# Second attention layer of a three-layer decoder: a group's value products and both rounds of ones products in one run, dense pieces in six places a group, output product in four units

## The chip, the cores and the metric

The kernel runs on one core of one Trainium2 chip. The metric is device time in microseconds (us) of one execution, as the median of the runs shown. PE is the matmul engine (TensorE; PEld are its weight loads), DVE the vector engine, ACT the scalar engine, POOL is GpSimd, SP issues DMAs. PSUM is the memory that matmuls write, in eight banks; SBUF is the working memory. "Clock" is TensorE's granted clock: 1.00 is 2.4 GHz, 0.50 is 1.2 GHz.

## The reference

The decoder has three parts: an int8-like self-attention, a cross-attention, and a block with a router and experts. The change touches the cross-attention alone, which for each of 16 batch items is, with 16 heads of 32 columns:

```
q = x @ Wq + bq          # x: 224 rows of 512
k = ctx @ Wk + bk        # ctx: 750 rows of 512
v = ctx @ Wv + bv
A = softmax(q @ k.T / sqrt(32))          # per head, 224 x 750
out = (A @ v).reshape(224, 512) @ We + be
x = layernorm(x + out)
```

## The kernel before

**Stages.** The program runs its layers one after the other. The second layer is one loop over 16 batch items (`b`), written out in full; each has four groups (`g`) of four heads. All five engines run their own instruction streams and meet by semaphores that count: `x2_rfr` (a maximum was taken), `x2_exp`, `x2_kmv`, `x2_qmv`, `x2_vmv`, `x2_clo` (a piece of k, q, v, or of the transposed input has left PSUM), `x2_omm`/`x2_ord` (output product made, read), `x2_ps` (POOL added exponentials).

**One group on PE.** The four heads of a group use banks 0 to 3. These banks take, in turn, the scores for a row maximum (`row_max`, four of them, for the *next* group) and the transposed scores for the exponentials (`scores`, three "steps" t of 250 keys, for this group). So these alternate strictly: maximum 0, scores 0, maximum 1, scores 1, maximum 2, scores 2, maximum 3. Scores t wait until DVE has reduced maximum t (`x2_rfr`); maximum t+1 waits until ACT has taken the exponential of scores t (`x2_exp`). After maximum 0 stand two small transposes, unit M, which need the group's maxima combined (`x2_nmx`, three small DVE instructions in `combine`).

**Value and ones products.** `values(u, g, t)` multiplies the exponentials of step t with v. `sums(n, g, r)` multiplies exponentials that POOL has added with ones, in two rounds r, which gives the softmax's divisors. Both write to bank 6 or 7. DVE then divides in `attend`. The value products of step t stand right behind the piece that follows maximum t+1; round 0 behind the value products of the last step; round 1 in the next group, ahead of its scores 0.

**Dense pieces.** Everything else on PE is cut into units, and these are spread as cover over the waits of the alternation: C (transposes of 125 rows of ctx, or of 112 rows of x, eight units), Q (four units, 224 columns), K (eight, 376 columns), VV (twelve, 256 columns, called V below), O (output product of the item before, two units of 512 columns). Except Q3, K6 and K7, they work for the next item, and O works for the item before. The table `WINDOWS[g]` says which units stand where: entry 0 behind maximum 0 and M, entry 2t+1 behind scores t, entry 2t+2 behind maximum t+1; here "slot 0" to "slot 6".

**Their banks.** Dense units and M take banks 4 and 5 in turn, in the order in which they stand, so a unit waits until the unit two places before it has left its bank (`earlier_in_bank`, `emptied`). V leaves by an ACT copy alone. C, Q and K leave by an ACT copy (the high part) and then by a DVE subtraction (the rest); O by a DVE addition.

**Order on DVE.** In `body`, for each group: reduce maximum 0, empty slot 0, divide for the group before; then for each t: empty slot 2t+1, reduce maximum t+1, empty slot 2t+2; at the end combine.

Of the kernel before, what the change touches and what calls it, by code (L numbers as in the profile page):

```python
# [27 lines left out]
HALF = NS // 2  # L28
# [66 lines left out]
def decoder_kernel(nc, a, out):  # L95
# [4 lines left out]
    with ctx:  # L100
# [1055 lines left out]
        with ExitStack() as st:  # L1156
# [48 lines left out]
        DV2 = D // 2  # L1205
        WINDOWS = (
            (((Q, 3),), ((K, 6),), ((K, 7),), ((O, 0),), ((C, 0), (C, 1)), ((O, 1),), ((C, 2), (C, 3))),
            (((C, 4), (C, 5)), ((K, 0),), ((C, 6), (C, 7)), ((K, 1),), ((VV, 0),), ((VV, 1), (VV, 2)), ((Q, 0),)),
            (((Q, 1),), ((K, 2),), ((VV, 3),), ((K, 3),), ((VV, 4),), ((VV, 5),), ((VV, 6),)),
            (((Q, 2),), ((K, 4),), ((VV, 7),), ((K, 5),), ((VV, 8),), ((VV, 9), (VV, 10)), ((VV, 11),)),  # L1210
# [26 lines left out]
        def earlier_in_bank(unit, first, last):  # L1237

            at = ORDER.index(unit) - 2
            while at >= 0 and not present(ORDER[at], first, last):  # L1240
                at -= 2
            if at >= 0:
                return ORDER[at], 0
            if first:
                return None, 0
            at = len(ORDER) + ORDER.index(unit) - 2 - 2 * (ORDER.index(unit) // 2)
            return ORDER[at], 1

        with phase("x2", "c", "x", "y0", "y1", "yb", "cmm", "chi", "clo", "qmm", "qhi", "qmv", "kmm", "khi", "kmv", "vmm", "vmv", "rmm", "rfr", "nmx", "tmm", "tmv",
# [38 lines left out]
            def _(sp):  # L1288
# [9 lines left out]
                def store(b, u):  # L1298
                    sp.wait_ge(o_read, b * 2 + 2)
                    fence(sp)  # L1300
                    sp.dma_start(r2_d[bass.ts(b, NS), :].rearrange("(t p) d -> p t d", p=HALF), y2[:, u, :, :]).then_inc(r2_out, 16)
# [44 lines left out]
            def _(pe):  # L1346
# [8 lines left out]
                def unit(kind, i, at, b, u):  # L1355
# [23 lines left out]
                    elif kind == K:  # L1379
                        pe.wait_ge(c_rest, b * NC2 + (MT if i % 2 else -(-HC // MC)))  # L1380
                        cols = slice(i // 2 * P, (i // 2 + 1) * P)
                        keys = slice((i % 2) * HC, (i % 2 + 1) * HC)
                        three(psum[:, at, 0:HC], lambda k: Wh["k"][:, k, cols], lambda k: Wl["k"][:, k, cols],
                              lambda k: ctxT_h[:, k, keys], lambda k: ctxT_l[:, k, keys]).then_inc(k_mm, 1)
                    elif kind == VV:
                        pe.wait_ge(c_rest, b * NC2 + (i // 2 + 1))
                        keys, cols = slice(i // 2 * MC, (i // 2 + 1) * MC), slice(i % 2 * DV2, (i % 2 + 1) * DV2)
                        three(psum[0:MC, at, 0:DV2], lambda k: ctxT_h[:, k, keys], lambda k: ctxT_l[:, k, keys],
                              lambda k: Wh["v"][:, k, cols], lambda k: Wl["v"][:, k, cols]).then_inc(v_mm, 1)
                    else:  # L1390
                        pe.wait_ge(attended, b * NG2 + NG2 + 2)
                        for g in range(NG2):
                            last = PE.matmul(psum[0:HALF, at, :], o2T[:, g, i * HALF:(i + 1) * HALF], We[:, g, :], start=(g == 0), stop=(g == NG2 - 1))
                        last.then_inc(o_mm, 1)

                def emptied(kind, i, b):
# [11 lines left out]
                    else:  # L1408
                        pe.wait_ge(o_read, b * 2 + (i + 1))
# [52 lines left out]
                def body(b, u, first, last):  # L1462
                    b_next, b_before = b + 1, b - 1 if not first else None
                    for g in range(NG2):
# [42 lines left out]
                        if not (first and g == 0):  # L1507
                            sums(n - 1, (g - 1) % NG2, 1)
                        for t in range(TP):
# [3 lines left out]
                            slot(2 * t + 2)  # L1513
                            next_values(t)
# [14 lines left out]
                def final():  # L1529
                    sums(NB * NG2 - 1, NG2 - 1, 1)  # L1530
                    for i in range(2):
                        if i == 0:
                            pe.wait_ge(o_read, 2 * NB - 2)
                            pe.wait_ge(t_moved, NB * NG2)
                        unit(O, i, 4 + i, NB - 1, 1)
# [3 lines left out]
            def _(act):  # L1539
# [19 lines left out]
                def body(b, u, first, last):  # L1559
                    for g in range(NG2):  # L1560
# [8 lines left out]
                        for t in range(TP):  # L1569
# [5 lines left out]
                            slot(2 * t + 2)  # L1575
# [7 lines left out]
            def _(dve):  # L1583
                PER = 4

                def unit(kind, i, at, b, u):
# [13 lines left out]
                    elif kind == O:  # L1600
                        if i == 0:
                            dve.wait_ge(y_ready, b + 1)
                        dve.wait_ge(o_mm, b * 2 + (i + 1))
                        V.tensor_tensor(y2[:, u, i, :], psum[0:HALF, at, :], y2[:, u, i, :], ALU.add).then_inc(o_read, 1)
# [18 lines left out]
                def body(b, u, first, last):  # L1623
                    for g in range(NG2):
# [4 lines left out]
                        def slot(i):  # L1629
                            for what in WINDOWS[g][i]:  # L1630
# [4 lines left out]
                        slot(0)  # L1635
# [5 lines left out]
                        for t in range(TP):  # L1641
                            slot(2 * t + 1)
                            if more:
                                reduce_max(n + 1, t + 1)
                            slot(2 * t + 2)
                        if more:
                            combine(n + 1, ch)
# [12 lines left out]
                def final():  # L1660
                    dve.wait_ge(attended, NB * NG2 + 1)
                    attend(NB * NG2 - 1, NG2 - 1, Chain(dve, dch, (NB * NG2 - 1) * 3 + 3))
                    for i in range(2):
                        unit(O, i, 4 + i, NB - 1, 1)
# [960 lines left out]
```

## Time and profile before

| what | value |
|---|---|
| median of 3 runs | 4358.63 us (4355.87 to 4361.25) |
| span of the profiled execution, first to last instruction | 4348.3 us |
| PE busy | 3429.6 us (79%) |
| weight loads (PEld) busy | 2482.9 us (57%) |
| DVE busy | 2546.7 us (59%) |
| ACT busy | 1685.4 us (39%) |
| POOL busy | 795.3 us (18%) |
| mean granted clock | 0.874 |

The span is the time from the first to the last profiled instruction of one execution; a run's time also holds what lies before and after it. That execution's own run time isn't listed; its span lies 10.3 us under the median of the runs. Busy shares are means over stages that have different limits, and a matmul's end is modelled, so for PE the start times of consecutive blocks say more than its busy share.

### The profile page before, as it was taken

Reading aid. Unit: us, or ns where it says so; the run is one execution under the profiler, and the core shown is the slowest. Engines: PE = TensorE matmul, PEld = TensorE weight load, DVE = VectorE, ACT = ScalarE, POOL = GpSimd, SP = SyncE. Lnnn points to the kernel's source line nnn. Section 1 sums busy time; section 2 is a strip of 40 time slices with the busy share of each in tenths; the row PEclk is TensorE's granted clock in tenths of the full one; section 3 lists DMA queues with packets and bytes.
Section 4 is the critical chain, followed back from the end, with each engine's and each line's share of the span. In section 5 each row is a group of like instructions: output and inputs, shape, how many; then the busy total and the mean of one; then the engine's idle time right before and its main releaser. Section 6 shows DMA issues by size and latency. Waiting matters only on the chain. (4 is left out here: it accounts for less than half of the span.)

```text
span 4348.3 us, 76007 instructions
## 1 busy us (share of the span) xinstructions
PE 3429.6 (79%) x30617; PEld 2482.9 (57%) x30658; DVE 2546.7 (59%) x3800; ACT 1685.4 (39%) x3064; POOL 795.3 (18%) x454
## 2 busy tenths in 40 slices
PE   0887731139584899999999999977995199999994
PEld 0343321126334777777777777744553199999993
DVE  8679878879983555555455555536875133333333
ACT  2222279978412333333333433322221133333332
POOL 0000000000000333333433334330000511111110
PEclk9999865555596999999999999978997599999997
DMA  3400032223123001110001110003200433333325
GB/s 150 179 1 1 30 102 80 79 78 95 45 99 124 20 29 33 48 32 29 28 28 33 35 45 28 10 5 87 48 21 20 168 98 101 82 92 86 82 43 149
DMA packets 140159, 276.40 MB, mean 64 GB/s; under 512 B 43464, under 2 KB 43464, under 8 KB 135776
## 3 DMA queue, kind: packets, MB, share of 16 engines
q1 hardware_dynamic: 124208, 239.60, 17.5%
q0 software_dynamic: 14592, 30.44, 4.0%
q8 instruction: 234, 3.83, 0.4%
q10 hardware_dynamic: 1072, 2.10, 0.2%
q14 instruction: 53, 0.43, 0.0%
HBM read 158.02 MB, written 102.23 MB: 60 GB/s over the span
## 5 line engine op out<-in xcount | busy, mean ns | idle before, releaser
L1608 DVE TENSOR_REDUCE arena<-psum 112x4 f32<-112x1504 f32 x256 | 440.1, 1719 | 303.0 <-PE psum L1429 302.6
L1573 ACT ACTIVATE arena<-psum 125x1792 f32<-125x1792 f32 x192 | 320.2, 1668 | 289.4 <-PE psum L1443 289.4
L1337 POOL TENSOR_TENSOR arena<-arena 125x896 f32<-125x896 f32 x128 | 269.7, 2107 | 681.6 <-ACT arena L1573 681.6
L1342 POOL TENSOR_TENSOR arena<-arena 125x896 f32<-125x896 f32 x128 | 269.3, 2104 | 292.6 <-ACT arena L1573 287.6
L802 ACT ACTIVATE arena<-arena,scales 112x224 bf16<-112x224 int8 x512 | 286.0, 559 | 35.6 <-DVEq L787 35.5
L717 PE MATMUL psum<-arena 64*112 64x224 bf16 x512 | 63.6, 401 | 274.6 <-DVEq L786 261.7
L2518 DVE TENSOR_TENSOR gelu_T_rest<-arena,gelu_T_high 128x384 fp32r<-128x384 f32 (+1 forms) x192 | 104.5, 547 | 269.2 <-ACT gelu_T_high L2464 269.2
L2379 PE MATMUL psum<-tokens_T_high,w_high 128*128 128x384 f32 (+1 forms) x768 | 255.5, 333 | 1.6 <-DVE tokens_T_rest L2493 1.6
L2381 PE MATMUL psum<-tokens_T_high,w_rest 128*128 128x384 f32 (+1 forms) x768 | 254.8, 332 | 0.0
L2380 PE MATMUL psum<-tokens_T_rest,w_high 128*128 128x384 f32 (+1 forms) x768 | 254.6, 332 | 0.0
L2357 POOL DMA_INDIRECT x_plus_h_rows<-arena x72 | 114.6, 1592 | 731.6 <-DVE arena L2528 727.3
L1598 DVE SCALAR_TENSOR_TENSOR k_T_rest<-psum,arena,k_T_high 128x376 fp32r<-128x376 f32 x128 | 77.9, 609 | 287.1 <-ACT k_T_high L1554 287.1
L1350 PE MATMUL psum<-Wv_high,ctx_T_high 128*125 128x256 f32 x768 | 231.3, 301 | 0.0
L2459 ACT ACTIVATE arena<-psum 128x384 f32<-128x384 f32 (+1 forms) x192 | 92.5, 482 | 353.6 <-PE psum L2381 352.7
L2379 PE MATMUL psum<-w_high,gelu_T_high 128*128 128x512 f32 (+1 forms) x576 | 228.7, 397 | 0.0
L2381 PE MATMUL psum<-w_high,gelu_T_rest 128*128 128x512 f32 (+1 forms) x576 | 224.9, 390 | 0.0
L2380 PE MATMUL psum<-w_rest,gelu_T_high 128*128 128x512 f32 (+1 forms) x576 | 224.4, 390 | 0.0
L1351 PE MATMUL psum<-Wv_rest,ctx_T_high 128*125 128x256 f32 x768 | 215.5, 281 | 0.0
L1352 PE MATMUL psum<-Wv_high,ctx_T_rest 128*125 128x256 f32 x768 | 215.4, 280 | 0.0
L717 PEld LDWEIGHTS psum<-arena 64*112 64x112 bf16 x512 | 40.9, 200 | 297.4 <-DVEq L786 284.1
L1451 PE MATMUL psum<-arena 125*32 125x224 f32 x3072 | 190.9, 367 | 5.4 <-ACT arena L1573 5.4
L1350 PE MATMUL psum<-ctx_T_high,Wk_high 128*128 128x376 f32 x512 | 184.1, 360 | 0.0
(362 smaller groups left out, 8738.8 us busy)
## 6 DMA issues: line engine op xcount, KB each, us to landing
arena<-L_ffn_moe_w SPq DMA_DIRECT2D x16, 2048.0 KB, 11.0
arena<-ctx SPq DMA_DIRECT2D x16, 1500.0 KB
rows_by_slot<-arena SPq DMA_DIRECT2D x1, 18200.0 KB, 52.1
arena<-x SPq DMA_DIRECT2D x14, 1024.0 KB, 13.4
arena<-arena SPq DMA_DIRECT2D x16, 896.0 KB, 7.0
arena<-x_after_attn SPq DMA_DIRECT2D x32, 448.0 KB, 16.3
dots_ints<-arena SPq DMA_DIRECT2D x16, 784.0 KB, 4.8
arena<-dots_ints SPq DMA_DIRECT2D x16, 784.0 KB, 5.6
```

Of the source, the lines that this page charges most:

```text
L802: last = S.activation(junk[:, hg % 2, j, :], d8[:, u, h, (j % 2) * NS:(j % 2 + 1) * NS], ACT.Exp, bias=col("lowest")[0:HALF], scale=col("m ...
L1337: G.tensor_tensor(some_exps[:, r, :, :], prob[:, t, :, 0:NS], prob[:, t, :, NS:2 * NS], ALU.add).then_inc(paired, 1)
L1342: G.tensor_tensor(some_exps[:, 0, :, :], some_exps[:, 0, :, :], prob[:, 1, :, s * NS:(s + 1) * NS], ALU.add).then_inc(paired, 1)
L1350: PE.matmul(to, wh(k), xh(k), start=(k == 0), stop=False)
L1351: PE.matmul(to, wh(k), xl(k), start=False, stop=False)
L1352: last = PE.matmul(to, wl(k), xh(k), start=False, stop=(k == KC - 1))
L1451: last = PE.matmul(psum[DH2 * j:DH2 * (j + 1), 6 + g % 2, 0:NS], vR[:, u, mt, h * DH2:(h + 1) * DH2], prob[:, t, j, s * NS:(s + 1) * NS], ...
L1573: S.activation(prob[:, t, :, :], score_psum(MC, 2 * NS), ACT.Exp, scale=SCALE2).then_inc(exp_done, 1)
L1608: return V.tensor_reduce(rmx[:, i // 2, i % 2, :], score_psum(HALF, HC), axis=AX.X, op=ALU.max).then_inc(r_free, 1)
L2379: PE.matmul(to, wh(k), xh(k), start=(k == 0), stop=False)
L2380: PE.matmul(to, wh(k), xl(k), start=False, stop=False)
L2381: last = PE.matmul(to, wl(k), xh(k), start=False, stop=(k == n - 1))
```

## The change

Three things change, all in the second layer's loop. The value products of a group's three steps and both rounds of ones products now stand in one run at the end of the group, behind maximum 3 (`values_and_sums`). Slot 6 is gone: entries 0 to 5 of `WINDOWS` hold all units. Of the 24 slots of an item eleven hold a pair whose second member is a C or Q unit: O0 to O3 with C0 to C3, V0 to V3 with C4 to C7, V4, V5 and V8 with Q0, Q1 and Q2; a twelfth holds V9 and V10, as before. The output product is cut into four units of 256 columns (`NO2 = 4`). DVE empties only the units ahead of a slot's last one before the maximum that follows; the last (or only) unit of slots 1, 3 and 5 is emptied behind it. The combination of the maxima moves to right behind maximum 3.

```diff
+        NO2 = 4
         WINDOWS = (
-            (((Q, 1),), ((K, 2),), ((VV, 3),), ((K, 3),), ((VV, 4),), ((VV, 5),), ((VV, 6),)),
+            (((VV, 3), (C, 7)), ((K, 2),), ((VV, 4), (Q, 0)), ((K, 3),), ((VV, 5), (Q, 1)), ((VV, 6),)),
...
                     else:
                         pe.wait_ge(attended, b * NG2 + NG2 + 2)
+                        rows, cols = slice(i // 2 * HALF, (i // 2 + 1) * HALF), slice(i % 2 * DV2, (i % 2 + 1) * DV2)
                         for g in range(NG2):
-                            last = PE.matmul(psum[0:HALF, at, :], o2T[:, g, i * HALF:(i + 1) * HALF], We[:, g, :], start=(g == 0), stop=(g == NG2 - 1))
+                            last = PE.matmul(psum[0:HALF, at, 0:DV2], o2T[:, g, rows], We[:, g, cols], start=(g == 0), stop=(g == NG2 - 1))
...
-                        def next_values(t):
-                            if t == 0:
-                                pe.wait_ge(attended, n + 1)
-                                if g == 0:
-                                    pe.wait_ge(v_moved, b * NV2 + NV2)
-                            pe.wait_ge(exp_done, n * TP + (t + 1))
-                            values(u, g, t)
-                            if t == TP - 1:
-                                sums(n, g, 0)
+                        def values_and_sums():
+                            pe.wait_ge(attended, n + 1)
+                            if g == 0:
+                                pe.wait_ge(v_moved, b * NV2 + NV2)
+                            for t in range(TP):
+                                pe.wait_ge(exp_done, n * TP + (t + 1))
+                                values(u, g, t)
+                            for r in range(ROUNDS):
+                                sums(n, g, r)
                         next_max(0)
                         dense((M, g), b, b_next, b_before, u, first, last)
                         slot(0)
-                        if not (first and g == 0):
-                            sums(n - 1, (g - 1) % NG2, 1)
                         for t in range(TP):
                             next_scores(t)
                             slot(2 * t + 1)
                             next_max(t + 1)
-                            slot(2 * t + 2)
-                            next_values(t)
+                            if t < TP - 1:
+                                slot(2 * t + 2)
+                        values_and_sums()
...
                         for t in range(TP):
-                            slot(2 * t + 1)
+                            empty(WINDOWS[g][2 * t + 1][:-1])
                             if more:
                                 reduce_max(n + 1, t + 1)
-                            slot(2 * t + 2)
-                        if more:
-                            combine(n + 1, ch)
+                                if t == TP - 1:
+                                    combine(n + 1, ch)
+                            empty(WINDOWS[g][2 * t + 1][-1:])
+                            if t < TP - 1:
+                                empty(WINDOWS[g][2 * t + 2])
```

Three places show how the instructions now stand, in the order of the program. In brackets are the semaphores that an instruction waits for.

DVE, group 2 of an item, from maximum 0 on, before. TENSOR_REDUCE takes a maximum, the `q_T_rest`, `k_T_rest` and `ctx_T_rest`/`x_T_rest` rows empty Q, K and C units, RECIPROCAL and the row behind it divide:

```order
L1608 TENSOR_REDUCE arena<-psum 112x4 [waits x2_rmm]
L1594 SCALAR_TENSOR_TENSOR q_T_rest<-psum,arena,q_T_high 128x224 [waits x2_qhi]
L1620 RECIPROCAL arena<-psum 128x224 [waits x2_sum]
L1621 TENSOR_TENSOR arena<-psum,arena 128x224 [waits x2_dch]
L1598 SCALAR_TENSOR_TENSOR k_T_rest<-psum,arena,k_T_high 128x376 [waits x2_khi]
L1608 TENSOR_REDUCE arena<-psum 112x4 [waits x2_rmm]
L1598 SCALAR_TENSOR_TENSOR k_T_rest<-psum,arena,k_T_high 128x376 [waits x2_khi]
```

The same place in the changed kernel:

```order
L1619 TENSOR_REDUCE arena<-psum 112x4 [waits x2_rmm]
L1600 TENSOR_TENSOR x_T_rest<-psum,x_T_high 128x4x112 [waits x2_chi]
L1631 RECIPROCAL arena<-psum 128x224 [waits x2_sum]
L1632 TENSOR_TENSOR arena<-psum,arena 128x224 [waits x2_dch]
L1619 TENSOR_REDUCE arena<-psum 112x4 [waits x2_rmm]
L1608 SCALAR_TENSOR_TENSOR k_T_rest<-psum,arena,k_T_high 128x376 [waits x2_khi]
L1604 SCALAR_TENSOR_TENSOR q_T_rest<-psum,arena,q_T_high 128x224 [waits x2_qhi]
```

Unit K2 was emptied ahead of the maximum 1 that is taken next, and is now emptied behind it, together with Q0 of the slot that follows.

PE, group 2, the end of slot 2 before, which is V3 alone, and what stands behind it (L1451 is a value product, L1439 the scores):

```order
L1350 MATMUL psum<-Wv_high,ctx_T_high 125x256
L1351 MATMUL psum<-Wv_rest,ctx_T_high 125x256
L1352 MATMUL psum<-Wv_high,ctx_T_rest 125x256
L1451 MATMUL psum<-arena 32x224 [waits x2_exp,x2_att]
L1451 MATMUL psum<-arena 32x224 x7
L1439 MATMUL psum<-q_T_high,k_T_high 125x224 [waits x2_rfr]
```

The same slot in the changed kernel, the end of V4 and the start of Q0:

```order
L1358 MATMUL psum<-Wv_high,ctx_T_high 125x256
L1359 MATMUL psum<-Wv_rest,ctx_T_high 125x256
L1360 MATMUL psum<-Wv_high,ctx_T_rest 125x256
L1358 MATMUL psum<-x_T_high,Wq_high 128x224 [waits x2_clo,x2_kmv]
L1359 MATMUL psum<-x_T_rest,Wq_high 128x224
```

The value products are gone from here, and the second unit, Q0, waits for `x2_kmv`: its bank is that of K2.

PE, the end of group 2 before (L1458 is a ones product, L1429 a row maximum):

```order
L1451 MATMUL psum<-arena 32x224 [waits x2_exp]
L1451 MATMUL psum<-arena 32x224 x7
L1458 MATMUL psum<-arena,ones 32x224 [waits x2_ps]
L1458 MATMUL psum<-arena,ones 32x224 x3
L1429 MATMUL psum<-k_T_high,q_T_high 112x376 [waits x2_rfr,x2_kmv,x2_qmv]
```

The end of group 2 in the changed kernel, from the last row of maximum 3:

```order
L1438 MATMUL psum<-k_T_high,q_T_rest 112x376 x4
L1460 MATMUL psum<-arena 32x224 [waits x2_exp,x2_att]
L1460 MATMUL psum<-arena 32x224 x7
L1460 MATMUL psum<-arena 32x224 [waits x2_exp]
L1460 MATMUL psum<-arena 32x224 x7
L1460 MATMUL psum<-arena 32x224 [waits x2_exp]
L1460 MATMUL psum<-arena 32x224 x7
L1467 MATMUL psum<-arena,ones 32x224 [waits x2_ps]
L1467 MATMUL psum<-arena,ones 32x224 x3
L1467 MATMUL psum<-arena,ones 32x224 [waits x2_ps]
L1467 MATMUL psum<-arena,ones 32x224 x3
L1438 MATMUL psum<-k_T_high,q_T_high 112x376 [waits x2_rfr,x2_kmv,x2_qmv]
```

All 24 value products and eight ones products of the group now follow each other.

## Rows read from the trace of the kernel before

**Rows 1.** Stretch, us; busy us of PE, PEld, DVE, ACT, POOL; clock; DMA share; GB/s.

```profile
1500.00:2800.00 1300.00, 1285.94 (x16198) 967.37 (x16198) 687.00 (x816) 502.02 (x676) 497.47 (x235) 1.00 0.10 32
```

**Rows 2.** Timeline (start us, us, engine, line, operation), PE: unit M, group 1, two items.

```profile
2485.86 0.26 PE L1360 MATMUL psum<-identb,arena 112*128 112x112 bf16 x2 [0.64 <-DVE arena L1615]
...
2580.13 0.26 PE L1360 MATMUL psum<-identb,arena 112*128 112x112 bf16 x2 [0.64 <-DVE arena L1615]
```

**Rows 3.** Timeline, PE: the first row of each block in group 2, to scores 1.

```profile
2413.72 0.43 PE L1429 MATMUL psum<-k_T_high,q_T_high 32*112 32x376 f32 x4
...
2414.52 0.35 PE L1350 MATMUL psum<-x_T_high,Wq_high 128*128 128x224 f32 x1
...
2416.03 0.58 PE L1458 MATMUL psum<-arena,ones 125*32 125x224 f32 x8
2416.54 0.37 PE L1439 MATMUL psum<-q_T_high,k_T_high 32*125 32x224 f32 x4
...
2417.59 0.44 PE L1350 MATMUL psum<-ctx_T_high,Wk_high 128*128 128x376 f32 x1
...
2419.84 0.43 PE L1429 MATMUL psum<-k_T_high,q_T_high 32*112 32x376 f32 x4
...
2420.54 0.38 PE L1350 MATMUL psum<-Wv_high,ctx_T_high 128*125 128x256 f32 x1
...
2422.15 0.96 PE L1451 MATMUL psum<-arena 125*32 125x224 f32 x16
2423.05 0.38 PE L1439 MATMUL psum<-q_T_high,k_T_high 32*125 32x224 f32 x4
```

**Rows 4.** Timeline, PE: last value products, with ones round 0, then the next block.

```profile
2434.77 0.96 PE L1451 MATMUL psum<-arena 125*32 125x224 f32 x16
...
2436.04 0.44 PE L1429 MATMUL psum<-k_T_high,q_T_high 32*112 32x376 f32 x4
```

**Rows 5.** Timeline, PE: two V units in one slot, then the next block.

```profile
2452.96 0.38 PE L1350 MATMUL psum<-Wv_high,ctx_T_high 128*125 128x256 f32 x1
...
2456.00 0.43 PE L1429 MATMUL psum<-k_T_high,q_T_high 32*112 32x376 f32 x4
```

**Rows 6.** Timeline, PE: an output unit, a maximum, two C units, values.

```profile
2376.26 3.69 PE L1393 MATMUL psum<-arena 128*112 128x512 f32 x8
2379.88 0.43 PE L1429 MATMUL psum<-k_T_high,q_T_high 32*112 32x376 f32 x4
...
2380.58 1.07 PE L1372 MATMUL psum<-ident,arena 125*128 125x125 f32 x8
2381.59 0.96 PE L1451 MATMUL psum<-arena 125*32 125x224 f32 x16
```

**Rows 7.** Timeline, ACT: the exponential behind the scores of 2416.54.

```profile
2417.70 1.67 ACT L1573 ACTIVATE arena<-psum 125x1792 f32<-125x1792 f32 x1 [1.13 <-PE psum L1443]
```

**Rows 8.** Timeline, DVE: maxima and one K unit of group 2.

```profile
2414.54 1.72 DVE L1608 TENSOR_REDUCE arena<-psum 112x4 f32<-112x1504 f32 x1 [0.53 <-PE psum L1429]
...
2420.55 0.61 DVE L1598 SCALAR_TENSOR_TENSOR k_T_rest<-psum,arena,k_T_high 128x376 fp32r<-128x376 f32 x1 [1.60 <-ACT k_T_high L1554]
2421.08 1.71 DVE L1608 TENSOR_REDUCE arena<-psum 112x4 f32<-112x1504 f32 x1
```

**Rows 9.** Groups by form, DVE, 1500 to 2800 us (busy us, mean ns): C units.

```profile
L1590 DVE TENSOR_TENSOR ctx_T_rest<-psum,ctx_T_high 128x500 fp32r<-128x500 f32 x84 | 53.9, 670 | 0.1
...
L1590 DVE TENSOR_TENSOR ctx_T_rest<-psum,ctx_T_high 128x8 fp32r<-128x8 f32 x14 | 2.2, 155 | 0.0
```

**Rows 10.** Waits, 1500 to 2800 us (total, times, longest): PE behind a K unit's emptying.

```profile
PEld psum L1372 <- DVE k_T_rest L1598: 4.0, 14, 0.3
```

**Rows 11.** Timeline, POOL: the addition for ones round 1.

```profile
2432.57 2.12 POOL L1337 TENSOR_TENSOR arena<-arena 125x896 f32<-125x896 f32 x1 [2.22 <-ACT arena L1573]
```

**Rows 12.** Busy time of two stretches of the first item; columns as in Rows 1.

```profile
1440.60:1444.00 3.40, 1.63 (x45) 1.16 (x38) 0.81 (x3) 1.66 (x1) 2.20 (x2) 1.00 0.00 0
1444.00:1447.40 3.40, 3.40 (x28) 2.30 (x31) 3.26 (x6) 1.16 (x2) 1.34 (x1) 0.50 0.00 0
```

More of the change, by code:

```diff
@@ L1247, in earlier_in_bank, with last_in_bank @@
             return ORDER[at], 1
+        def last_in_bank(parity):
+            at = len(ORDER) - 2 + parity
+            while not present(ORDER[at], False, True):
+                at -= 2
+            return ORDER[at]
         with phase("x2", "c", "x", "y0", "y1", "yb", "cmm", "chi", "clo", "qmm", "qhi", "qmv", "kmm", "khi", "kmv", "vmm", "vmv", "rmm", "rfr", "nmx", "tmm", "tmv",
@@ L1298, in store @@
                 def store(b, u):
[L1299 removed]
+                    sp.wait_ge(o_read, b * NO2 + NO2)
                     fence(sp)
@@ L1529, in final @@
                 def final():
[L1530 to L1535, printed above, removed]
+                    for i in range(NO2):
+                        if i < 2:
+                            earlier = last_in_bank(i)
+                            emptied(*earlier, batch_of(earlier, NB - 2, NB - 1, None))
+                        else:
+                            emptied(O, i - 2, NB - 1)
+                        unit(O, i, 4 + i % 2, NB - 1, 1)
                 loop(pe, first, body, final)
@@ L1574, in body @@
                             slot(2 * t + 1)
-                            slot(2 * t + 2)
+                            if t < TP - 1:
+                                slot(2 * t + 2)
                 def first():
@@ L1602, in unit @@
                             dve.wait_ge(y_ready, b + 1)
-                        dve.wait_ge(o_mm, b * 2 + (i + 1))
-                        V.tensor_tensor(y2[:, u, i, :], psum[0:HALF, at, :], y2[:, u, i, :], ALU.add).then_inc(o_read, 1)
+                        dve.wait_ge(o_mm, b * NO2 + (i + 1))
+                        to = y2[:, u, i // 2, i % 2 * DV2:(i % 2 + 1) * DV2]
+                        V.tensor_tensor(to, psum[0:HALF, at, 0:DV2], to, ALU.add).then_inc(o_read, 1)
                 def reduce_max(m, i):
@@ L1627, in body, with empty @@
                         ch = Chain(dve, dch, n * 3 + 2) if not first or g else Chain(dve, dch, 2)
-                        def slot(i):
-                            for what in WINDOWS[g][i]:
+                        def empty(some):
+                            for what in some:
                                 if present(what, first, last):
@@ L1634, in body @@
                             reduce_max(n + 1, 0)
-                        slot(0)
+                        empty(WINDOWS[g][0])
                         if not (first and g == 0):
@@ L1641, in body @@
                         for t in range(TP):
-                            slot(2 * t + 1)
+                            empty(WINDOWS[g][2 * t + 1][:-1])
                             if more:
                                 reduce_max(n + 1, t + 1)
-                            slot(2 * t + 2)
-                        if more:
-                            combine(n + 1, ch)
+                                if t == TP - 1:
+                                    combine(n + 1, ch)
+                            empty(WINDOWS[g][2 * t + 1][-1:])
+                            if t < TP - 1:
+                                empty(WINDOWS[g][2 * t + 2])
                 def first():
@@ L1662, in final @@
                     attend(NB * NG2 - 1, NG2 - 1, Chain(dve, dch, (NB * NG2 - 1) * 3 + 3))
-                    for i in range(2):
-                        unit(O, i, 4 + i, NB - 1, 1)
+                    for i in range(NO2):
+                        unit(O, i, 4 + i % 2, NB - 1, 1)
                 loop(dve, first, body, final)
```

8 lines of the change are left out of this document (4 added, 4 removed).

## Prediction

> **What bounds the kernel now.** I read the busy times by stretch first, then the PE timeline inside the second layer, then who waits for whom there. Between 1500 and 2800 us PE is busy for 1286 of 1300 us at a clock of 1.00, while DVE and ACT have hundreds of us to spare [rows 1]. PE's instruction stream is the bound of this stage, and the rest of the program is not touched. One batch item takes 2580.13 - 2485.86 = 94.27 us [rows 2]; 14 of the 16 items have this full pattern.
>
> The PE timeline gives each block's cost, from its first matmul to that of the next block [rows 3]: a maximum with M 0.80 (alone 0.70), Q 1.51 to 1.53, K 2.25, V 1.61, scores 1.04 to 1.05, a ones round standing alone 0.51, the value products of a step 0.90. Values with ones round 0 behind them take 1.27 [rows 4], so a round that joins a run costs 1.27 - 0.90 = 0.37: a run has a start-and-end cost of 0.14. Two V units in one slot take 3.04 against 2 x 1.61 = 3.22 [rows 5], so a unit that joins another saves 0.18. An O unit takes 3.62 and a pair of C units 1.01 [rows 6].
>
> The sum for one item before: 16 maxima 11.2, four M 0.4, 12 scores 12.5, value and ones runs 4 x (0.51 + 2 x 0.90 + 1.27) = 14.3, dense slots 4 x 1.53 + 8 x 2.25 + 8 x 1.61 + 2 x 3.04 + 4 x 1.01 + 2 x 3.62 = 54.4. That is 92.8, so 94.27 holds some 1.5 us of waiting; the largest piece is 0.64 at M of group 1, for the combined maxima [rows 2].
>
> **What the change saves on PE.** A run of three value steps and two rounds is 0.14 + 3 x 0.76 + 2 x 0.37 = 3.16 against 3.58: 0.42 less a group, 1.7 an item. Dense slots now: K 18.0; Q3 1.53; V6, V7 and V11 4.83; V9 with V10 3.04; V with Q three times 1.43 + 1.53 = 2.96; V with C four times 1.43 + 0.59 = 2.02 (a C unit is half of 1.01 less 0.18, plus 0.18); O with C four times 1.72 + 0.59 = 2.31 (half of 3.62 less 0.18). That is 53.6, or 0.8 less. No row shows a 256-column O unit. Its bounds: 1.43, what V's twelve matmuls of that width take, and 1.9, half of 3.62 plus a fixed part again; I take 1.72, since O's own row is nearest. Floor: 92.8 - 2.5 = 90.3.
>
> The combination right behind maximum 3 removes the 0.64 at M. The same goes for PE's waits behind a K unit that DVE empties late, 0.3 each in group 1 [rows 10]. About 1.3 of the 1.5 us goes; V6 alone behind scores 2 keeps its 0.23 (below).
>
> **What it adds: two cover times.** Behind scores: the exponential starts 2417.70 - 2416.54 = 1.16 after the first score and takes 1.67 [rows 3, 7], so with a hand-over of 0.05 the next maximum may start at 2.88; scores take 1.04, so the slot must fill 1.84. V6 and V11 alone (1.61) leave 0.23 each. Behind a maximum that starts at X: DVE's reduction starts 2414.54 - 2413.72 = 0.82 later [rows 3, 8] and takes 1.72, so scores may start at X + 2.59. Formerly the slot and 0.90 of values lay there; now the slot alone. K7 and K0 reach X + 2.95, enough. In slot 0 Q3 reaches X + 0.80 + 1.53 = 2.33 and V7 2.41: waits of 0.26 and 0.18, since ones round 1 no longer lies there.
>
> **What it adds: the second unit of a pair.** This decides. Banks 4 and 5 alternate, so the second unit of slot 2 or 4 takes the bank of the last unit of slot 1 or 3, and DVE now empties that unit behind the reduction. With X as above, DVE starts that subtraction at X + 2.46 (in the rows one DVE instruction starts 0.08 before the last one's end [rows 8]). For K it takes 0.61 [rows 8], so PE may go on at X + 3.12. PE is there at X + 0.70 + 1.43 = 2.13 when V stands first: a wait of **0.99**. ACT's half of the emptying is long done by then, because it follows an exponential that ended before X. This happens for Q0 (behind K2), Q1 (K3), Q2 (K4) and V10 (K5). C6 waits for C5, which is 0.67 and a small second piece of 0.155 less the 0.08 [rows 9]: X + 3.25, a wait of 1.12. C1 waits for C0, X + 3.18, but O1 lies ahead until X + 2.42: 0.76. Before, DVE emptied K first and then reduced, PE's cover of slot and values being long enough.
>
> No other second unit waits: in slots 1, 3, 5 and 0 the bank was emptied a whole step earlier. Ones round 1 needs POOL's 2.12 us addition [rows 11], which starts when the third exponential ends, near X of maximum 3; the round stands at X + 0.70 + 2.4 + 0.4 = 3.5, so it is covered. So is M: even if the three small instructions behind the reduction took as long as another reduction, its maxima would be there at X + 4.3, and PE comes to it at X + 0.70 + 3.16 + 0.70 = 4.56. SP's loads come no later than they are wanted: the last C unit of an item now ends in group 2 instead of group 1, and the next first C unit comes two groups later.
>
> **The sum.** New waits: 4 x 0.99 + 1.12 + 0.76 + 0.26 + 0.18 + 2 x 0.23 = 6.8. An item: 90.3 + 6.8 = 97.1, that is +2.8. Fourteen items: +39. The first item has no O, so C1 stands right behind a maximum and waits 3.18 - 0.70 = 2.5; the five pair waits of groups 1 to 3 (5.1) and the short ones (0.9) stay, floor and old waits give back 3.8, and the rest of group 0 about evens out: +5. The last has few dense units and gains from the joined runs, some -2. Together +42: the span goes from 4348.3 to about 4390, and the median, which lies 10.3 above the span, to **4400**.
>
> Bounds: O units of 1.43 to 1.9 move an item by -1.2 to +0.7, less where C1's wait takes it up, so -12 to +11 us; a hand-over of 0.02 or 0.1 in place of 0.05 moves six waits by some 0.05 each, 4 us; the first and last items are good to 5 us each. The likeliest case alone: 4384 to 4417.
>
> **Rivals.**
> *The pairs don't wait (faster).* If DVE had emptied the bank by the time the first unit ends, only 0.26 + 0.18 + 2 x 0.23 = 0.9 of waiting would stay: 91.2 an item, -3.1, about 4310. The mechanism turns where the six waits together fall under about 2.8 us, 0.47 each. For it: floor and joined runs are sure. Against it: the order on DVE puts each of these subtractions behind a 1.72 us reduction, and the row in which PE waits for such a subtraction today [rows 10] shows the bank rule at work. 6%, and the rule above stands for it.
> *Half of it (no change).* The joins save more than the rows give, since the price of going straight from maxima to values, and from full array to scores, stands in no row. There are 24 fewer changes of block an item, at 0.10 each in my sum. At 0.2 each the item comes out at 94.7 and the time near 4365. 6%.
> *The clock falls.* In the first item PE idled for half of a 3.4 us stretch, and the next one ran at 0.50 [rows 12]. If a wait of 1 us did this once an item, 3.4 us at half clock would cost 1.7 us: 14 x 1.7 = +24, about 4424; at all six places +143, about 4543. Against it: the longest new wait is 1.12 us against 1.84 there (2.88 - 1.04), and M's present 0.64 with the transposes behind it, which does not differ much from a wait followed by a C unit, leaves the clock at 1.00 [rows 1]. 10%.
>
> The forecast has 78%. A measurement here can tell about 0.2%, 9 us. Slower takes the forecast and the clock, 88%; faster 6%; the same 6%. The range runs from 4384, the forecast's low end, to 4424, the first case of the clock.
>
> **What would show it.** In the changed profile PE's busy time inside the layer falls from 99% to some 93%, with M of the same group 97 us apart in consecutive items. The list of waits names PE waiting for `k_T_rest` and `ctx_T_rest` rows on DVE, about 1 us each, six an item; waits of 0.2 to 0.3 for the maximum appear in groups 0 and 3; M's 0.64 is gone; the run of values and ones is 3.16 long. It would be wrong if these waits were below 0.5 each, if the 256-column O unit took 2 us or more, or if the clock left 1.00 inside the layer.

## Result, and the profile after

| what | before | changed |
|---|---|---|
| median | 4358.44 us (4355.87 to 4361.25, 4 runs) | 4406.98 us (4404.96 to 4407.21, 4 runs) |
| span of the profiled execution | 4348.3 us | 4403.1 us |
| run time of that execution | not listed | 4404.96 us |

The ratio is 1.0112, with a 95% interval of 1.01 to 1.0125: slower by 1.1%, 7 us over the 4400 of the forecast and inside its range. The layer accounts for the whole difference of the medians. From the first M to the M that opens the second item takes 99.6 us against 92.6 (+7.0); the 14 items of the full pattern take +45.9 together; from there to the store the last item takes 95.64 against 99.99 (-4.4). That is +48.5, as the medians say. The two spans differ by 6.3 us more. Of these 3.4 lie ahead of the layer and 2.9 behind it, where the kernels are the same: the profiled execution of the kernel before was a short one in these parts.

The same stretch as in [rows 1], with the same columns:

```profile
1500.00:2800.00 1300.00, 1228.48 (x15894) 992.56 (x15887) 687.80 (x811) 486.20 (x652) 478.61 (x226) 1.00 0.10 31
```

PE is busy for 1228 of 1300 us, 94.5%, where it was 99%; the clock stays at 1.00, so the time lies in waits. The timeline of PE in the changed kernel, M of group 1 in two consecutive items, answers to [rows 2]:

```profile
2233.84 0.27 PE L1368 MATMUL psum<-identb,arena 112*128 112x112 bf16 x2
...
2331.36 0.27 PE L1368 MATMUL psum<-identb,arena 112*128 112x112 bf16 x2
```

An item takes 97.52 us against 94.27, and the wait of 0.64 that stood at this M is gone. Who waits for whom on PE in the changed kernel, 1500 to 2800 us (total us, times, longest; PEld rows are those of the weight loads ahead of the same matmuls):

```profile
PEld psum L1358 <- DVE k_T_rest L1608: 50.2, 54, 1.0
PE psum L1358 <- DVE k_T_rest L1608: 39.0, 54, 0.7
PEld psum L1380 <- DVE ctx_T_rest L1600: 26.1, 26, 1.1
PE psum L1380 <- DVE ctx_T_rest L1600: 18.0, 26, 0.9
PE psum L1368 <- DVE arena L1626: 8.1, 14, 0.9
```

Four waits an item for `k_T_rest` (54 in 13.3 items) and two for `ctx_T_rest` (26): the six places that were forecast. (A PE row shows less than the whole wait, since the modelled end of the last matmul covers part; the distance between first matmuls, "by block starts" below, is the measure. A PEld row can show a wait while PE itself still works.) The last row, M waiting for the combined maxima once an item, was not forecast.

One such place is slot 2 of group 2, V4 and then Q0. PE's timeline there, first the start and last row of V4, then the first of Q0 and of the scores:

```profile
2263.11 0.39 PE L1358 MATMUL psum<-Wv_high,ctx_T_high 128*125 128x256 f32 x1
...
2264.54 0.28 PE L1360 MATMUL psum<-Wv_high,ctx_T_rest 128*125 128x256 f32 x1
2265.53 0.37 PE L1358 MATMUL psum<-x_T_high,Wq_high 128*128 128x224 f32 x1 [0.70 <-DVE k_T_rest L1608]
...
2267.05 0.37 PE L1448 MATMUL psum<-q_T_high,k_T_high 32*125 32x224 f32 x4
```

And DVE's timeline at the same time:

```profile
2263.23 1.72 DVE L1619 TENSOR_REDUCE arena<-psum 112x4 f32<-112x1504 f32 x1 [0.93 <-PE psum L1438]
2264.87 0.60 DVE L1608 SCALAR_TENSOR_TENSOR k_T_rest<-psum,arena,k_T_high 128x376 fp32r<-128x376 f32 x1
```

Read it from DVE: the reduction starts at 2263.23 and runs 1.72; K2 is emptied behind it, until 2265.47; Q0, which takes K2's bank, starts 0.06 later. V4 to Q0 takes 2.42, that is 1.43 of work and 0.99 of waiting.

### The profile page after: what moved, and what is told of

Same layout as the page of the kernel before. It is cut to its first block and busy times, and to the rows that moved or that the text cites. A ratio compares the mean times of both kernels' runs of the same rounds, so it can differ in the third digit from the quotient of the medians.

```text
span 4403.1 us, 76625 instructions
## 1 busy us (share of the span) xinstructions
PE 3422.4 (78%) x30914; PEld 2557.8 (58%) x30914; DVE 2576.7 (59%) x3832; ACT 1687.7 (38%) x3064; POOL 794.2 (18%) x454
## 5 line engine op out<-in xcount | busy, mean ns | idle before, releaser
L2472 ACT ACTIVATE arena<-psum 128x384 f32<-128x384 f32 (+1 forms) x192 | 92.5, 482 | 353.2 <-PE psum L2394 352.2
L1359 PE MATMUL psum<-ctx_T_rest,Wk_high 128*128 128x376 f32 x512 | 171.1, 334 | 0.0
L1360 PE MATMUL psum<-ctx_T_high,Wk_rest 128*128 128x376 f32 x512 | 171.1, 334 | 0.0
## 6 DMA issues: line engine op xcount, KB each, us to landing
arena<-x SPq DMA_DIRECT2D x14, 1024.0 KB, 13.3
```

Of the source, the lines that this page charges most:

```text
L1359: PE.matmul(to, wh(k), xl(k), start=False, stop=False)
L1360: last = PE.matmul(to, wl(k), xh(k), start=False, stop=(k == KC - 1))
```

## Experiments

Nine more kernels ran. Each ratio is against the kernel before, run beside it again, with medians of 4355.37 to 4359.09 us. There are two theories on what costs the 3.2 us an item: **banks** (the second unit of a pair waits for a bank that DVE empties behind the reduction) and **cover** (without values in the slots, scores and maxima wait for DVE's reductions and ACT's exponentials, whatever the banks do).

### DVE empties the whole slot ahead of the maximum

```diff
                         for t in range(TP):
-                            empty(WINDOWS[g][2 * t + 1][:-1])
+                            empty(WINDOWS[g][2 * t + 1])
                             if more:
                                 reduce_max(n + 1, t + 1)
                                 if t == TP - 1:
                                     combine(n + 1, ch)
-                            empty(WINDOWS[g][2 * t + 1][-1:])
```

> The changed kernel, but DVE empties all units of slots 1, 3 and 5 ahead of the maximum that follows, as before the change. Bank theory (the second unit of a pair waits for a bank that is emptied behind the reduction): the six waits of about 1 us an item go, 5.9 us; in their place the reductions start up to 0.5 us later and scores wait some 0.8 us an item in all. An item falls from 97.55 to about 92.5 us, the time to about 4330. Cover theory (what costs is that the value products no longer lie behind each maximum, and the pair waits only stand where PE would otherwise wait ahead of the scores): the waits move to the scores, an item stays near 97 us, the time near 4400.

Measured: 4326.97 us (4325.36 to 4328.52), ratio 0.993 (0.9914 to 0.9947); an item takes 92.5. PE's waits for DVE in this kernel, same stretch:

```profile
PEld psum L1448 <- DVE arena L1619: 26.3, 70, 0.6
...
PE psum L1368 <- DVE arena L1626: 8.2, 14, 0.9
PE psum L1448 <- DVE arena L1619: 6.1, 14, 0.4
```

No wait for a bank is left. In its place scores wait for the later reduction. By block starts that is three places an item: about 0.5 us behind C6, 0.13 behind K0 and 0.06 behind K7. PE's timeline, C6 and the scores behind it:

```profile
2206.01 0.55 PE L1380 MATMUL psum<-ident,arena 112*128 112x112 f32 x4
2207.00 0.37 PE L1448 MATMUL psum<-q_T_high,k_T_high 32*125 32x224 f32 x4 [0.43 <-DVE arena L1619]
```

The C unit takes 0.99 until the scores, against 0.48 to 0.52 where nothing waits. DVE's emptying moved ahead of its reduction gives back 80 us of 4407.

### The joined run alone, in the layout of before

```diff
-                        def next_values(t):
...
+                        def values_and_sums():
+                            pe.wait_ge(attended, n + 1)
...
                             slot(2 * t + 1)
                             next_max(t + 1)
                             slot(2 * t + 2)
-                            next_values(t)
+                        values_and_sums()
```

> The kernel before with one part of the change: value products and both ones rounds in one run at the end of a group; seven slots, whole output units and DVE's order stay. If a joined run is worth what it saves on PE (0.42 us a group), the time falls by 27 us to about 4331. By the cover times (scores may start 2.6 to 3.0 us after the maximum, and the slot alone now lies between): waits of 0.7 to 1.3 us ahead of scores in seven places, of 0.3 to 0.6 ahead of scores 0 in four, some 7.6 us an item against 1.7 saved and 1.5 of old waits; an item near 98.7 us, the time near 4420.

Measured: 4424.36 us, ratio 1.0156 (1.014 to 1.0173); an item takes 98.75. The waits of PE in this kernel for the reduction (L1605), 1500 to 2800 us:

```profile
PEld psum L1439 <- DVE arena L1605: 116.4, 159, 1.2
PE psum L1439 <- DVE arena L1605: 82.5, 146, 1.0
```

Here cover decides: slots cut for 0.90 of values behind them are too short without these, and scores wait for the maximum at three places in each group. The new layout is what makes the run bearable.

### A third bank for the dense units

Dense units of the changed kernel go round banks 4, 5 and 7; value and ones products always use bank 6 and wait for the division of the group before.

```diff
         def bank(unit):
-            return 4 + ORDER.index(unit) % 2
+            return (4, 5, 7)[ORDER.index(unit) % 3]
...
-            at = ORDER.index(unit) - 2
+            at = ORDER.index(unit) - 3
...
-                            pe.wait_ge(attended, n + 1)
+                            pe.wait_ge(attended, n + 2)
```

> The changed kernel with a third PSUM bank for dense units: value and ones products of all groups use bank 6 alone, which one run at a group's end allows, and dense units take banks 4, 5 and 7 in turn, so a unit waits for the one three places before it. DVE's order, slots and pairs stay. Bank theory: all six waits go and nothing takes their place, an item falls by 5.9 us to about 91.7, the time to about 4320. Cover theory: scores wait instead, the time stays near 4400.

Measured: 4314.65 us (4312.68 to 4316.79), ratio 0.9902 (0.9886 to 0.9919); an item takes 91.75. PE's timeline, a V unit with Q behind it, then the scores (first row of each):

```profile
2214.75 0.39 PE L1357 MATMUL psum<-Wv_high,ctx_T_high 128*125 128x256 f32 x1
...
2216.30 0.27 PE L1357 MATMUL psum<-x_T_high,Wq_high 128*128 128x224 f32 x1
...
2217.73 0.37 PE L1447 MATMUL psum<-q_T_high,k_T_high 32*125 32x224 f32 x4
```

V to Q takes 1.55 in these rows instead of 2.42, and the pair 2.98 instead of the 3.94 of V4 with Q0 above, in the same layout, with DVE's order as in the changed kernel. By block starts the full items of the two kernels differ at the six pairs alone, by 5.8 us together; all other blocks agree to 0.01 to 0.02. No wait on the division appeared, though the values have one bank fewer. Together with the first experiment this shows the banks; of the cover theory only about 1 us an item is left in this layout.

### POOL's bias addition moved

POOL adds the bias to the input rows once an item (`y2 += be`, L1339). It stood ahead of the item's group 0; here it stands in group 1, behind POOL's first addition. All else is the changed kernel.

```diff
-                        pool.wait_ge(y_in[u], y_count(b, u))
-                        G.tensor_tensor(y2[:, u, :, :], y2[:, u, :, :], be[:, :].unsqueeze(1).broadcast_to([HALF, 2, D]), ALU.add).then_inc(y_ready, 1)
...
+                                if g == 1 and r == 0:
+                                    pool.wait_ge(y_in[u], y_count(b, u))
+                                    G.tensor_tensor(y2[:, u, :, :], y2[:, u, :, :], be[:, :].unsqueeze(1).broadcast_to([HALF, 2, D]), ALU.add).then_inc(y_ready, 1)
```

> The changed kernel with POOL's addition of the bias to the rows of x (2.4 us, once an item) moved from the item's start to behind its first addition in group 1. If that addition is what stretches the first small DVE instruction of the combination at the end of group 3 from 0.15 to 2 us, it takes 0.15 here, PE's wait of 0.65 us at M of group 0 goes, and the wait of 0.26 ahead of scores 0 of group 0 that the sum had comes in its place: 0.4 us an item, the time 5 to 6 us lower, about 4401. If it is something else, that instruction stays at 2 us and the time at 4407.

The end of a group 3 in the changed kernel shows why it was tried. PE's timeline, first rows of maximum 3, the values, the ones products, maximum 0 and M:

```profile
2303.23 0.43 PE L1438 MATMUL psum<-k_T_high,q_T_high 32*112 32x376 f32 x4 [0.15 <-ACT arena L1582]
...
2303.93 2.48 PE L1460 MATMUL psum<-arena 125*32 125x224 f32 x48
2306.23 0.94 PE L1467 MATMUL psum<-arena,ones 125*32 125x224 f32 x16
2307.10 0.43 PE L1438 MATMUL psum<-k_T_high,q_T_high 32*112 32x376 f32 x4
...
2308.39 0.26 PE L1368 MATMUL psum<-identb,arena 112*128 112x112 bf16 x2 [0.52 <-DVE arena L1626]
```

DVE's timeline there, the reduction of maximum 3 and the three instructions that combine:

```profile
2304.06 1.72 DVE L1619 TENSOR_REDUCE arena<-psum 112x4 f32<-112x1504 f32 x1 [5.38 <-PE psum L1438]
2305.82 1.98 DVE L1624 TENSOR_TENSOR arena<-arena 112x8 f32<-112x8 f32 x1
2307.83 0.18 DVE L1625 TENSOR_SCALAR arena<-arena 112x8 bf16<-112x8 f32 x1
2308.05 0.19 DVE L1626 SCALAR_TENSOR_TENSOR arena<-arena 112x8 bf16<-112x8 f32 x1
```

And POOL's:

```profile
2303.34 2.10 POOL L1345 TENSOR_TENSOR arena<-arena 125x896 f32<-125x896 f32 x1 [3.75 <-ACT arena L1582]
2305.40 2.38 POOL L1339 TENSOR_TENSOR arena<-arena 112x1024 f32<-112x1024 f32 x1
```

DVE's instruction on 8 columns takes 1.98 and ends at 2307.80; POOL's bias addition ends at 2307.78. Measured with the addition elsewhere: 4399.78 us (4398.35 to 4400.38), ratio 1.0096 (1.0079 to 1.0112); an item takes 97.23 against 97.5. The two ratios' intervals overlap, so the mechanism rests on the trace. The group of this instruction by form (count | busy us, mean ns | idle), first the changed kernel, then this one, 1500 to 2800 us:

```profile
L1624 DVE TENSOR_TENSOR arena<-arena 112x8 f32<-112x8 f32 x54 | 35.2, 653 | 1.9
```

```profile
L1625 DVE TENSOR_TENSOR arena<-arena 112x8 f32<-112x8 f32 x54 | 9.0, 167 | 1.9
```

The mean falls from 653 to 167 ns, and M's wait goes. Instead, the scores behind Q3 wait; their first row in this kernel:

```profile
2211.15 0.38 PE L1449 MATMUL psum<-q_T_high,k_T_high 32*125 32x224 f32 x4 [0.23 <-DVE arena L1620]
```

By block starts Q3 grows from 1.50 to 1.81, 0.31, so of the 0.65 at M 0.3 an item remains as gain: 97.5 - 0.65 + 0.31 = 97.2.

### Third bank and moved addition together

> The version that should beat both: the third dense bank together with POOL's later addition. If the two causes are apart, their gains add: an item loses 5.87 and 0.35 us against the changed kernel and comes to 91.4, the time to 4308 (4314.65 less 7). If they share cover, less: no lower than 4314.

Measured: 4310.58 us (4307.26 to 4315.55), ratio 0.9897 (0.9881 to 0.9914); an item takes 91.43. This is the fastest of all; from the third bank alone it differs by less than the intervals tell, in the trace by 0.32 an item. Its stretch, columns as in [rows 1]:

```profile
1500.00:2800.00 1300.00, 1290.25 (x16944) 1057.21 (x16946) 707.77 (x863) 521.01 (x697) 513.25 (x242) 1.00 0.11 32
```

PE is at 99% again, and the stretch holds 14.2 items where it held 13.8. The weight loads grow by more than that, from 967 to 1057 us: the output product in four units makes 16 loads more an item, and PE's matmuls overlap them.

### The first step's values apart

The kernel with the third bank, with the value products of step 0 taken out of the run and put behind slot 2: one run more a group. It asks what a start and end of a run costs, and with it the rival in which each change of block costs 0.2.

```diff
                             if t < TP - 1:
                                 slot(2 * t + 2)
-                        values_and_sums()
+                            if t == 0:
+                                values_of((0,))
+                        values_of((1, 2))
+                        for r in range(ROUNDS):
+                            sums(n, g, r)
```

> The kernel with the third dense bank, but the value products of the first step stand apart again, behind slot 2, so that each group has two more changes of block and nothing else differs; where PE stands in slot 2 no wait is left that they could fill. By the rows (0.14 us for a run's start and end) an item grows by 0.56 us, from 91.75 to 92.3, the time by 9 us to about 4324. If a change of block costs 0.2 us, as the rival had it in which the joins outweigh the waits, an item grows by 1.6 us and the time to about 4340.

Measured: 4333.48 us, ratio 0.9949 (0.9933 to 0.9966); an item takes 93.07, 1.32 more. By time this stands between the two cases and settles nothing. The trace splits it: 0.56 lies in the blocks, the rest at M of group 0. PE's wait there (1.3 us in the mean, where the third-bank kernel has 0.6), and the combining instruction on DVE:

```profile
PE psum L1367 <- DVE arena L1629: 18.3, 14, 1.6
```

```profile
2173.69 2.04 DVE L1627 TENSOR_TENSOR arena<-arena 112x8 f32<-112x8 f32 x1
```

A shorter run at the group's end brings PE to M earlier, and POOL's addition holds the maxima as long as before. So the edit was made again on the kernel with the third bank and the moved addition:

> The best version so far (third bank, POOL later, 91.43 us an item) with the value products of the first step apart again behind slot 2. There M of group 0 no longer waits for POOL, so only the price of two changes of block a group is left: by the rows 0.14 us a group, an item 92.0, the time 8 us above the best version, about 4319. If a change of block costs 0.2 us each: an item 93.0, the time about 4333.

Measured: 4323.48 us (4315.84 to 4325.41), ratio 0.9915 (0.9899 to 0.9932); an item takes 91.97, against 91.43 without the split. Against the kernel before, run beside each, the times are 35.3 and 44.8 us lower: 9.5 apart where 8 was expected. PE's timeline in this kernel, the values apart and the scores behind them, then the remaining run and the next maximum:

```profile
2175.58 0.96 PE L1460 MATMUL psum<-arena 125*32 125x224 f32 x16
2176.47 0.38 PE L1448 MATMUL psum<-q_T_high,k_T_high 32*125 32x224 f32 x4
...
2186.99 1.72 PE L1460 MATMUL psum<-arena 125*32 125x224 f32 x32
2188.52 0.94 PE L1467 MATMUL psum<-arena,ones 125*32 125x224 f32 x16
2189.39 0.43 PE L1438 MATMUL psum<-k_T_high,q_T_high 32*112 32x376 f32 x4
```

0.89 and 2.40 against 3.16 in one piece: a run more costs 0.13 to 0.14 us, the 0.14 that the rows of before gave. The rival, which counts two changes of block for it, wanted 0.4.

### The run undone, with DVE emptying first

The first experiment's kernel, with values back behind each slot 2t+2, round 0 behind the last step and round 1 in the next group. It keeps the new layout, which has no slot 6.

```diff
                             if t < TP - 1:
                                 slot(2 * t + 2)
-                        values_and_sums()
+                            next_values(t)
```

> The kernel in which DVE empties slots ahead of the maximum, with the run undone: value products behind each maximum's slot and ones round 1 in the next group, as before the change; the six slots, the pairs and the output product in four units stay. If the layout does not need the run, an item grows from 92.55 by the 1.7 us of the joins to 94.2 and the time is that of before, about 4355. By the cover times the end of a group, without slot 6 and with only 1.3 us of products behind maximum 3, makes the next maximum 0 wait 0.6 to 1.1 us for the reduction, 3.4 us an item, M of group 0 waits 1 us more, and some 1 us of waits ahead of the scores goes: an item near 97.6 us, the time near 4400.

Measured: 4437.22 us (4432.02 to 4437.56), ratio 1.0184 (1.0167 to 1.0201), 37 us over what was expected; an item takes about 99.7. Busy times of three stretches in it, columns as in [rows 1]:

```profile
2216.40:2219.80 3.40, 3.25 (x45) 2.48 (x48) 0.86 (x1) 1.97 (x2) 1.57 (x1) 1.00 0.02 5
2219.80:2223.20 3.40, 1.14 (x20) 0.48 (x12) 3.30 (x5) 0.00 (x0) 2.87 (x2) 0.99 0.00 0
2223.20:2226.70 3.50, 3.37 (x22) 2.96 (x22) 1.59 (x1) 0.69 (x2) 0.00 (x0) 0.53 0.00 0
```

In the middle stretch PE was busy for 1.14 of 3.40 us, and in the next the granted clock was 0.53, near the 1.2 GHz level. This is the clock rival of the prediction, which the full items of the changed kernel did not meet; here it comes about once an item. PE's timeline shows the two waits that emptied the stretch, maximum 0 for the reduction and M for the combined maxima:

```profile
2220.81 0.43 PE L1438 MATMUL psum<-k_T_high,q_T_high 32*112 32x376 f32 x4 [0.65 <-DVE arena L1622]
...
2223.33 0.34 PE L1368 MATMUL psum<-identb,arena 112*128 112x112 bf16 x2 [1.74 <-DVE arena L1629]
```

The second is POOL's addition again: the combining instruction took 2.03 here. So the next kernel is the same with the addition moved.

> The kernel with the run undone, and POOL's addition in group 1. That kernel came out 37 us above what was expected, 99.7 us an item against 97.6. If the excess is the clock, which fell to 0.50 about once an item right behind a wait of 1.7 us at M of group 0, and if that wait is POOL's addition holding the small DVE instruction, then both go: M of group 0 loses 1.7 us and the slow Q unit behind it 1.3 us or more, an item comes to about 96.3 and the time to about 4390, at a clock of 1.00 in the layer. If the excess lies in the layout itself, the time stays above 4425.

Measured: 4382.36 us (4378.99 to 4385.63), ratio 1.0053 (1.0036 to 1.007); an item takes 96.3 and the clock stays at 1.00. What is left, in PE's waits of this kernel:

```profile
PE psum L1439 <- DVE arena L1623: 47.2, 54, 1.1
```

Once a group the next maximum 0 waits 0.7 to 1.2 us, by block starts, for the reduction of maximum 3: where slot 6 is gone, 1.27 of values and round 0 is all that lies between the two. The joined run of 3.16 is the cover there.

## Why the prediction was right

**The floor.** Forecast 90.3 an item. The best kernel, in which no wait for a bank is left, has 91.43. Waits for a reduction or an exponential stay in it: 0.31 at Q3, 0.20 at V7, 0.23 at V6 and at V11, about 1 us together. That leaves 90.5. The joined run is 3.16 long, as forecast (2303.93 to 2307.10 in the rows). An output unit of 256 columns with a C unit behind it takes 2.34 against 2.31 in the sum. The floor was right to some 0.2.

**The pair waits.** Forecast 0.99 at Q0, Q1, Q2 and V10, 1.12 at C6, 0.76 at C1. By block starts V takes 2.41 to 2.42 until Q0, Q1 and Q2, as forecast (1.43 and 0.99). The fairer measure is each pair until the block behind it, against the same pair in the kernel with three banks, since the second unit is 0.1 shorter there: 0.97 to 1.01 at Q0, Q1, Q2 and V10, 1.09 at C6, 0.73 at C1. That is 5.8 an item, where the sum had 5.84. PE's timeline of the changed kernel, O1, C1 and the scores behind them:

```profile
2222.82 1.98 PE L1402 MATMUL psum<-arena 128*112 128x256 f32 x8
2225.30 0.65 PE L1380 MATMUL psum<-ident,arena 125*128 125x125 f32 x4 [0.51 <-DVE ctx_T_rest L1600]
2225.88 0.38 PE L1448 MATMUL psum<-q_T_high,k_T_high 32*125 32x224 f32 x4
```

O1 takes 2.48 until C1, which is the 1.72 and 0.76 of the sum, but in part by chance: an O unit ahead of a C unit that doesn't wait takes 1.82. The pair takes 3.06 against 2.34, so the wait is 0.72. That these waits, and nothing else, turn a gain into a loss is shown by two kernels that take them away by different means, 80 us (DVE's order) and 92 us (a third bank) faster than the change. The rival "the pairs don't wait" was priced at 4310 and 91.2 an item; the kernel with three banks and the moved addition, in which they don't, took 4310.58 and 91.43.

**The step that was mis-sized: M of group 0.** The prediction held M to be covered, "even if the three small instructions behind the reduction took as long as another reduction". They took 2.42 (2305.82 to 2308.24) where the reduction takes 1.72, since the first of them lasted until POOL's bias addition beside it had ended. PE would have been at M 4.57 after the start of maximum 3 (2303.23 to 2307.10, and 0.70 for maximum 0), as worked out; the maxima were there after 5.01. The wait of 0.65 an item takes the place of the 0.26 at the scores behind Q3, which therefore did not show: 97.1 + 0.65 - 0.26 = 97.5. Over 14 items that is 5 to 6 of the 7 us over the forecast. With the addition moved the kernel shows 97.23 and the wait behind Q3, of 0.31.

The Trainium skill, page "SBUF — State Buffer", section "Who interferes with whom", says that VectorE and GpSimd share one pair of ports as an exclusive lock, and that a VectorE instruction with two inputs in SBUF contends with a GpSimd instruction that reads SBUF. The trace agrees: the instruction, which compares two pieces in SBUF, began 0.42 after POOL's addition, took 1.98 and ended with it, and takes 0.17 in the mean without it; and the reduction, whose input is PSUM, kept its 1.72 beside POOL's other addition. The prediction had not weighed this, though the kernel before shows it. DVE's row of the instruction there, then POOL's bias addition beside it:

```profile
1704.31 0.81 DVE L1613 TENSOR_TENSOR arena<-arena 112x8 f32<-112x8 f32 x1
```

```profile
1702.71 2.39 POOL L1331 TENSOR_TENSOR arena<-arena 112x1024 f32<-112x1024 f32 x1
```

Once an item it lasts 0.81 to 1.15 us there, and 1.97 to 2.32 in the changed kernel, where it starts sooner after POOL's; in both it ends 0.02 to 0.03 us behind POOL's addition, each time. The other three an item take 0.15 to 0.17.

**First and last item.** Forecast +5 and -2, measured +7.0 and -4.4; that the two errors cancel is luck.

**The clock** stayed at 1.00 through the full items, as taken. Inside the layer it did fall, in the first item, which the prediction's "longest new wait is 1.12" left out although it had worked out a wait of 2.5 there, at C1. Busy times of two stretches of the changed kernel, columns as in [rows 1]:

```profile
1440.60:1444.10 3.50, 1.08 (x20) 0.59 (x12) 2.31 (x2) 0.05 (x1) 3.42 (x2) 1.00 0.00 0
1444.10:1450.90 6.80, 6.07 (x72) 4.07 (x76) 2.54 (x3) 2.71 (x3) 2.57 (x2) 0.50 0.01 2
```

The kernel before has 3.40 us at 0.50 in the same place [rows 12], so the changed one has 3.4 us more of it, worth at most half of that, 1.7 us, by estimate: it can be most of the 2.0 that the first item took over the forecast, but no run separates it.

**The changes of block.** The rival at 0.2 a change needs a floor of 90.3 - 2.4 = 87.9; the floor is 90.5. The split run says the same, 0.14 where it wanted 0.4. Its count is off too: in the traces an item has 72 stretches of one kind of block (dense, scores, maxima, values with ones) before and 56 after, 16 fewer and not 24.

**Two smaller slips.** The bounds listed for the likeliest case, +11 and +4, reach 4415 and not 4417. And the 10.3 us between span and median are not what lies before and after a run's instructions: where both are listed, a run's time is some 1.9 us above its span. Since the prediction adds a difference to the median of the same kernel, its result does not suffer.

**The parts together.** The run alone costs 4.5 an item (98.75), and the layout without the run costs 2.0 (96.3, measured only with DVE emptying first and the addition moved). Both together cost 3.2 with the change's order on DVE, gain 1.8 with DVE emptying first, 2.5 with a third bank and 2.8 with the addition moved as well. Layout and run need each other, and they gain only where the second unit of a pair finds its bank empty.

## What to carry to other kernels

Where two banks alternate, work out for the second unit of every pair which unit it takes the bank of, and what the emptying engine does ahead of emptying it; a long instruction put ahead of a short emptying is paid on the engine that is the bound. When work is taken out of a slot, check every wait that it covered, at the place it left and in the kernel's shortest slots, before counting what the joined run saves. For a chain of tiny instructions on DVE, look at what POOL does beside it: one with two inputs in SBUF lasted here until POOL's instruction had ended.

## What the runs showed of the hardware

A DVE maximum of two pieces of 112x8 elements, both in SBUF, took 0.15 to 0.17 us alone. Beside a POOL addition of 2.3 to 2.4 us it took 0.81 to 1.15 us in the kernel before and 1.96 to 2.32 us in the changed kernel and those with the addition where it was, and ended 0.02 to 0.03 us behind it. In the kernel with the run undone a wait of 1.74 us at M, with 0.65 ahead of it, was followed by 3.5 us at a clock of 0.53. In the full items of the changed kernel five waits of 0.97 to 1.09 us and one of 0.73 an item left the clock at 1.00, and so did waits of some 1.4 at M with the first step's values apart.
